# Four changes in a fused WKV, mixture-of-experts and FFN kernel: top-six routing, a Newton step in PSUM, the shared expert of batch 2, the order of the first part

### What is the reference?

```python
def _bi_wkv(r, k, v, w, u, time_emb):        # r = x, k = v = side, time_emb = cond
    tf = sigmoid(sum(time_emb, -1))[:, None, None]
    decay = exp(-exp(w))[None, :] * (0.5 + 0.5 * tf[:, :, 0])
    ek = exp(minimum(k, 30.0)); ekv = ek * v
    # forward and backward scans over time: a = a * decay + ekv, b = b * decay + ek
    euk = exp(minimum(u + k, 30.0))
    num = nf + nb - ekv + euk * v
    den = df + db - ek + euk
    return sigmoid(r) * (num / maximum(den, 1e-8)) * (0.8 + 0.2 * tf)

def _moe_infer(x, gate_w, w_gate, w_up, w_down):     # x [2048, 512], 64 experts
    scores = softmax(x @ gate_w.T)
    topk_w, topk_i = top_k(scores, 6)
    # the first 64 tokens of each expert, in token order, fill its slots: buf [E, 64, H]
    y = einsum('eci,eih->ech', silu(buf @ w_gate) * (buf @ w_up), w_down)
    return sum over the 6 of y[expert, slot] * (topk_w * valid)

x = x + _moe_infer(h0) + (silu(h0 @ sw_gate) * (h0 @ sw_up)) @ sw_down   # h0 = wkv of layer 0
x = x + (silu(h1 @ w_gate) * (h1 @ w_up)) @ w_down                       # h1 = wkv of layer 1
```

### What was edited?

It does five things.

1. Routing: the six largest probabilities are marked by replacing them with -1, and a compare and multiply turns the marks into keys. The index search, the one-hot tiles and their reduction are gone. Exponentials stay in PSUM, and one multiply with a broadcast replaces four.
2. The Newton step of the first part's ratio writes its result to PSUM (`seed`).
3. Gate and up of the shared expert for batch 2 move from the first part to the expert groups 0 to 5. Its down tiles follow, two per group, in groups 6 and 7, then gate and up of batch 3 in groups 8 to 13 and its first two down tiles in groups 14 and 15.
4. The last two down tiles of batch 3 come behind the last expert.
5. All engines have a new order in the first part; the passes over the keys begin earlier among the units. Rows of the shared expert for batches 2 and 3 leave by two small buffers, tile by tile.

```diff
@@ Newton step @@
-                V.scalar_tensor_tensor(out=den_inv, in0=den_inv, scalar=2.0, in1=seed[:, :],
+                V.scalar_tensor_tensor(out=seed[:, :], in0=den_inv, scalar=2.0, in1=seed[:, :],
                                        op0=ALU.subtract, op1=ALU.mult).then_inc(S["wkv_chain"], 1)
...
                 V.scalar_tensor_tensor(out=x0_of(b, unit % NJ)[:, :], in0=num[:, :], scalar=neg_scale[:, unit:unit + 1],
-                                       in1=den_inv, op0=ALU.mult, op1=ALU.mult).then_inc(S["wkv_ready"], 1)
+                                       in1=seed[:, :], op0=ALU.mult, op1=ALU.mult).then_inc(S["wkv_ready"], 1)
@@ routing @@
-                for tt in range(TT):
-                    ins = V.tensor_scalar(xrow[:, tt, C:XR], pexp[:, tt, :], prec[:, tt:tt + 1], None, ALU.mult)
-                ins.then_inc(S["p_ready"], 1)
+                V.tensor_tensor(xrow[:, :, C:XR], logit_bank[:, 0:TT * E].rearrange("p (t e) -> p t e", e=E),
+                                prec[:, :].rearrange("p (t o) -> p t o", o=1).to_broadcast([P, TT, E]), ALU.mult).then_inc(S["p_ready"], 1)
...
-                for tt in range(TT):
-                    ins = V.max_index(top8_i[:, tt, :], top8[:, tt, :], xrow[:, tt, C:XR])
-                ins.then_inc(chain, 1)
-                vec.wait_ge(chain, b * OPS + 2)
-                V.tensor_copy(top8_f[:, :, :], top8_i[:, :, :]).then_inc(chain, 1)
+                V.memset(top8[:, :, TOPK:8], -1.0).then_inc(S["top6_ready"], 1)
...
-                for half in range(2):
-                    at = slice(half * TT // 2, (half + 1) * TT // 2)
-                    vec.wait_ge(chain, b * OPS + 3 + 2 * half)
-                    V.tensor_tensor(onehot[:, :, :, :],
-                                    iota_e[:, :].rearrange("p (a b e) -> p a b e", a=1, b=1).to_broadcast([P, TT // 2, TOPK, E]),
-                                    top8_f[:, at, 0:TOPK].rearrange("p t (k o) -> p t k o", o=1).to_broadcast([P, TT // 2, TOPK, E]),
-                                    ALU.is_equal).then_inc(chain, 1)
-                    vec.wait_ge(chain, b * OPS + 4 + 2 * half)
-                    V.tensor_reduce(mkey[:, at, :], onehot[:, :, :, :].rearrange("p t k e -> p t e k"), AX_X,
-                                    ALU.add).then_inc(chain, 1)
-                vec.wait_ge(chain, b * OPS + 7)
+                vec.wait_ge(S["top6_ready"], b + 1)
                 for tt in range(TT):
-                    ins = V.tensor_scalar(mkey[:, tt, :], mkey[:, tt, :], key_col[:, b * TT + tt:b * TT + tt + 1], None, ALU.mult)
-                ins.then_inc(S["mask_ready"], 1)
+                    ins = V.match_replace(mkey[:, tt, :], top8[:, tt, :], xrow[:, tt, C:XR], -1.0)
+                ins.then_inc(S["chosen"], 1)
+                vec.wait_ge(S["chosen"], b + 1)
+                V.scalar_tensor_tensor(out=mkey[:, :, :], in0=mkey[:, :, :], scalar=0.0,
+                                       in1=key_col[:, b * TT:(b + 1) * TT].rearrange("p (t o) -> p t o", o=1).to_broadcast([P, TT, E]),
+                                       op0=ALU.is_lt, op1=ALU.mult).then_inc(S["mask_ready"], 1)
@@ TensorE: batch 2 leaves the first part (part of the new order) @@
             logits(3)
-            shared_gate_up(2, 0)
-            for tt in range(TT):
-                turn_rows(3, tt)
-            shared_gate_up(2, 1)
+            turn_rows(3, 0)
+            turn_rows(3, 1)
+            shared_down_rows(1, 2)
+            turn_rows(3, 2)
+            turn_rows(3, 3)
             turn_mask(3)
-            shared_gate_up(2, 2)
-            shared_gate_up(2, 3)
+            shared_down_rows(1, 3)
             turn_slots()
-            shared_gate_up(2, 4)
@@ TensorE: among the experts @@
+            def late(g, off):
+
+                if g < SM:
+                    late_gate_up(2, g, off)
+                elif g < SM + 2:
+                    if off != 1:
+                        late_down(2, 2 * (g - SM) + off // 2)
+                elif g < 2 * SM + 2:
+                    late_gate_up(3, g - SM - 2, off)
+                else:
+                    late_down(3, g - 2 * SM - 2, ((0, 1, 2), (3, 4), (5,))[off])
+
+            for n in range(E):
+                step(Expert(0, n), th=n >= 1, xt=n < E - 2, dn=n >= 2)
+                if n % 4 < 3:
+                    late(n // 4, n % 4)
             step(Expert(0, E), gu=False, xt=False)
             step(Expert(0, E + 1), gu=False, th=False, xt=False)
+            for tt in range(2, TT):
+                late_down(3, tt)
@@ VectorE: passes over the keys among the units (part of the new order) @@
             den_half(13)
-            num_half(13)
+            slot_rounds(0, 0, 1)
+            shared_h(1, 2)
+            slot_rounds(0, 1, 3)
+            num_half(13)
+            slot_rounds(0, 3, 4)
...
             logit_max(3)
-            slot_rounds(1, 0, 3)
+            slot_rounds(1, 4, 5)
             probabilities(3)
-            shared_h(2, 0)
+            slot_rounds(1, 5, 6)
             token_keys(3)
-            slot_rounds(1, 3, 7)
-            shared_h(2, 1)
-            slot_rounds(1, 7, 8)
+            slot_rounds(1, 6, 8)
             keep_best(1)
-            slot_rounds(2, 0, 4)
-            shared_h(2, 2)
-            slot_rounds(2, 4, 8)
+            slot_rounds(2, 0, 8)
```

More of the change, by code:

```diff
@@ L119, in adaln_ffn_kernel @@
             cond_sb = sb("cond_sb", [P, B, P], stack=early)
-            key_col, gate_sb = sb("key_col", [P, NT // P], stack=early), sb("gate_sb", [P, NJ * E], stack=early)
+            gate_sb = sb("gate_sb", [P, NJ * E], stack=early)
             xrow = sb("xrow", [P, TT, XR], stack=early)
-            passing = [sb(f"passing{n}", [P, T], stack=early) for n in range(5)]
-            x_sb = sb("x_sb", [P, 2, 2, T], stack=early)
-            nmax, psums = sb("nmax", [P, TT], stack=early), sb("psums", [P, TT], stack=early)
@@ L134, in adaln_ffn_kernel @@
-            empty_f = sb("empty_f", [P, E], stack=early)
             ek_odd = sb("ek_odd", [P, T], stack=early)
             side_third = sb("side_third", [P, T], stack=early)
+            x_sb = sb("x_sb", [P, 2, 2, T], stack=early)
+            passing = [sb(f"passing{n}", [P, T], stack=early) for n in range(2)]
+            sdn = sb("sdn", [P, SM, C], stack=early)
+            y_sh = sb("y_sh", [P, 2, C], stack=early)
+            passing += [sb(f"passing{n}", [P, T], stack=early) for n in range(2, 5)]
@@ L143, in adaln_ffn_kernel @@
+            nmax, psums = sb("nmax", [P, TT], stack=early), sb("psums", [P, TT], stack=early)
+            prec = sb("prec", [P, TT], stack=early)
+            tok_f, tok_h, empty_f = (sb(n, [P, E], stack=early) for n in ("tok_f", "tok_h", "empty_f"))
             den_inv = cond_sb[:, :, :].rearrange("p b t -> p (b t)")
@@ L297, in _ @@
                 sp.dma_start(sum_even[NT - 2 * T + tt * P:NT - 2 * T + (tt + 1) * P, :], y_sh[:, 0, :]).then_inc(S["zero_sent"], DMA)
[L298 to L301, removed]
+            first_summand(0)
+            load_ahead(3)
+            first_summand(1)
+            load_ahead(4)
+            first_summand(2)
+            load_ahead(5)
+            load_ahead(6)
+            load_gu(Expert(0, 0), first=True)
+            load_dn(Expert(0, 0), first=True)
+            load_ahead(7)
+            store_rows(0, 0)
             store_x0(0)
-            store_rows(0, 0)
-            load_ahead(7)
+            first_summand(3)
             store_rows(0, 1)
             load_ahead(8)
+            load_ahead(9)
+            load_gu(Expert(0, 1), first=True)
+            load_dn(Expert(0, 1), first=True)
+            load_ahead(10)
+            load_ahead(11)
+            load_ahead(12)
             store_rows(0, 2)
-            first_summand(0)
-            load_ahead(9)
+            store_x0(1)
+            sp.dma_start(sum_odd[NT:NT + CAP, :], x_rows[0:CAP, :]).then_inc(S["acc_init"], DMA)
+            load_gu(Expert(0, 2), first=True)
             store_rows(0, 3)
[L311 to L317, removed]
+            store_rows(1, 0)
+            load_dn(Expert(0, 2), first=True)
+            store_x0(2)
+            load_gu(Expert(0, 3), first=True)
+            store_rows(1, 1)
+            load_dn(Expert(0, 3), first=True)
+            store_rows(1, 2)
             sp.dma_start(sum_even[NT:NT + CAP, :], x_rows[0:CAP, :]).then_inc(S["acc_init"], DMA)
+            store_rows(1, 3)
             load_ahead(13)
-            store_x0(1)
-            for tt in range(TT):
-                store_rows(1, tt)
-            store_x0(2)
             load_side(0, 0, NU)
@@ L333, in expert_group, with store_late, late_group @@
                     load_dn(Expert(i, off))
[L335 to L339, removed]
+            def store_late(b, tt):
+                sp.wait_ge(S["sh_y_ready"], b * TT + tt + 1)
```

(229 more changed lines are left out.)

90 lines of the change are left out of this document (39 added, 51 removed).

### Where does the old version spend its time?

The page is one execution under the profiler, slowest core; times in us unless marked ns, Lnnn a source line. Parts: engine busy times, 40 slices in busy tenths (PEclk is TensorE's granted clock), DMA queues, the critical chain, the costliest instruction groups (busy, mean ns, idle before and its releaser), DMA issues.

```text
span 1270.4 us, 15843 instructions
## 1 busy us (share of the span) xinstructions
PE 1137.4 (90%) x5237; PEld 726.5 (57%) x5237; DVE 720.0 (57%) x1036; ACT 493.7 (39%) x870; POOL 432.0 (34%) x309
## 2 busy tenths in 40 slices
PE   2789788989999989889888299999999999999997
PEld 1334344434444444434343288878887888888886
DVE  7899998946546556444554343354434644464442
ACT  4464662123343333333333343363335333443331
POOL 6868772037667666556666100000000000000000
PEclk9889888989999999999998599999999999999999
DMA  4953312049999999999999733225322442224220
GB/s 139 342 214 113 142 65 71 37 150 354 360 354 357 366 365 361 358 354 355 353 362 351 243 135 100 99 75 210 121 99 75 150 182 100 100 75 144 91 72 34
DMA packets 67690, 254.98 MB, mean 201 GB/s; under 512 B 8080, under 2 KB 16528, under 8 KB 58832
## 3 DMA queue, kind: packets, MB, share of 16 engines
q1 hardware_dynamic: 55856, 236.36, 51.6%
q0 software_dynamic: 11776, 17.83, 6.3%
HBM read 230.57 MB, written 28.05 MB: 204 GB/s over the span
## 4 chain that ended last, share of the span: by engine, by line
PE 40%; DMA 10%; ACT 2%; issue 2%; POOL 2%; DVE 1%; SPq 0%; DVEq 0%; POOLq 0%; ACTq 0%
PE bank L1570 28%; PE bank L1583 12%; DMA side_sb<-in_side_u 7%; DMA acc_odd<-y_e,sidx_now 2%; DMA acc_even<-y_e,sidx_now 1%; ACT L789 1%; ACT gu_raw L795 1%; POOL wkv_tmp L407 1%; DMA wkv_tmp<-acc_odd 1%; ACT gu_raw L789 0%; ACT wkv_tmp L703 0%; POOL acc_even L488 0%; POOL acc_odd L488 0%; DVE wkv_tmp L956 0%; DVE gu_raw L1293 0%
## 5 line engine op out<-in xcount | busy, mean ns | idle before, releaser
L1570 PE MATMUL bank<-x1f_hi,dn_hi 128*128 128x512 f32 x512 | 200.7, 392 | 5.8 <-DVE x1f_lo L1285 3.2
L1465 PE MATMUL bank<-gu_raw,xs 128*64 128x352 f32 x1024 | 173.5, 483 | 29.5 <-DMA gu_raw<-in_moe_gu 28.7
L1570 PE MATMUL bank<-x1f_hi,dn_lo 128*128 128x512 f32 x512 | 199.7, 390 | 0.0
L1570 PE MATMUL bank<-x1f_lo,dn_hi 128*128 128x512 f32 x512 | 199.7, 390 | 0.0
L1259 DVE TENSOR_TENSOR gu_raw<-gu_raw,bank 128x512 f32<-128x512 f32 x64 | 44.0, 688 | 208.7 <-ACT gu_raw L812 208.7
L1465 PEld LDWEIGHTS bank<-gu_raw,xs 128*64 128x64 f32 x1024 | 71.1, 141 | 133.5 <-issue 86.0
L812 ACT ACTIVATE gu_raw<-bank 128x512 f32<-128x512 f32 x64 | 38.3, 598 | 259.2 <-PE bank L1570 259.2
L1570 PEld LDWEIGHTS bank<-x1f_hi,dn_hi 128*128 128x128 f32 x512 | 96.5, 188 | 28.7 <-ACT gu_raw L795 5.1
L1570 PEld LDWEIGHTS bank<-x1f_lo,dn_hi 128*128 128x128 f32 x512 | 96.5, 189 | 19.9
L1570 PEld LDWEIGHTS bank<-x1f_hi,dn_lo 128*128 128x128 f32 x512 | 96.4, 188 | 20.0
L1489 PE MATMUL bank<-dn_raw,hs 128*64 128x256 f32 (+1 forms) x768 | 99.6, 395 | 2.6 <-ACT hs L722 1.3
(11 more groups left out here) (165 smaller groups left out, 1946.1 us busy)
## 6 DMA issues: line engine op xcount, KB each, us to landing
gu_raw<-in_moe_gu SPq DMA_DIRECT2D x64, 1408.0 KB, 23.3
dn_raw<-in_ffn_w SPq DMA_DIRECT2D x64, 768.0 KB, 4.4
dn_raw<-in_moe_down SPq DMA_DIRECT2D x64, 512.0 KB, 21.4
dn_raw<-in_moe_tail SPq DMA_DIRECT2D x64, 192.0 KB, 23.4
side_sb<-in_side_u SPq DMA_DIRECT2D x27, 256.0 KB, 10.5
x_rows<-xrow SPq DMA_DIRECT2D x4, 1152.0 KB, 4.8
x_sb<-in_x_u SPq DMA_DIRECT2D x8, 512.0 KB, 3.8
acc_even<-y_sh SPq DMA_DIRECT2D x16, 256.0 KB, 6.4
```

Source lines behind the costliest of these rows:

```text
L1465: mm = pe.matmul(moe_bank[s][side * CAP:(side + 1) * CAP, 0:I], xs[:, s4, j, :], gu_raw[:, at:at + I], start=j == 0, stop=j == NJ - 1)
L1570: mm = pe.matmul(dst[:, :], w[:, s, at:at + P], x[c % 2][:, j * T:(j + 1) * T], start=j == 0 and n == 0, stop=j == NJ - 1 and n == 2)
```

### How long did it take before?

| What | Value |
|---|---|
| time, median of 3 runs | 1274.14 us (1273.16 to 1274.66) |
| the profiled execution's own time, and its span | 1272.3 us, 1270.4 us |
| busy: PE, DVE, ACT, POOL | 1137.4, 720.0, 493.7, 432.0 us |
| the slot lists are written (VectorE, L1172) | 259.19 us |
| first expert matmul | 267.9 us |
| first FFN matmul of the long run | 729.04 us |
| VectorE up to 290 us: index search L1005 | 3.2 us, and 1.2 us for its value loads |
| VectorE up to 290 us: cast L1008, key multiply L1026 | 0.7 us, 3.0 us |
| VectorE up to 290 us: product L946 into the other buffers | 8 times 874 ns |

### Faster or slower?

Change in run time: -4.0%.

The changed kernel takes 1223.15 us (median of 4 runs, 1219.55 to 1224.03) against 1274.16 us (4 runs); the ratio is 0.9595 with a 95% interval of 0.9575 to 0.9616, so 51 us less. The profiled execution's span fell from 1270.4 to 1217.7 us, by 52.7 us; that of the changed kernel belongs to its run of 1219.55 us, the lower end, so that differences of a few us between single stretches lie within the spread of the runs.

A forecast was written before the change was run, and what follows sets the result against it. VectorE was taken to bound the kernel to about 260 us, weight transfers to 706 us, then TensorE. Of 41 us removed, 8 become waits, leaving 33; less 3 given back, net 30 us: 1244 us, range 1231 to 1262.

The forecast's parts named there:

- VectorE sets the pace until the slot lists are written: First part, up to about 260 us: VectorE is the bound, busy 19.31 of 20 us in a typical slice.
- 33 us of routing: Four routings on VectorE ahead of the slot lists: about 42 us of operations leave, 9 us come in.
- 5 us of products behind the Newton step: First part, VectorE: the 1483 ns product should come down to the 874 ns of its other form, 8 times.
- 3 us of batch 2: First part, VectorE: about five products of batch 2, 0.67 to 0.69 us each, leave.
- I expect some 8 us of it to become waits: First part: of 41 us removed, some 8 us become VectorE waits for GpSimd, ScalarE and the longer PSUM chain.
- I give back 3 us for groups in which TensorE is full: Expert stage: transfers hide most of batch 2's 44 moved matmuls; full TensorE groups cost 3 us.
- The two down tiles behind the last expert: End of the expert stage: the two down tiles fall where TensorE mostly waits; no size given.
- The strongest way to slower: Expert groups: TensorE becomes the bound, fifteen take about 3 us more, front gains only 35 us; 1284 us, slower chance 0.05.
- the 33 us of the forecast itself: Front: after the waits, the experts were to start about 33 us earlier.

### Why the prediction fell short

The prediction was 1244 us with a range of 1231 to 1262 us, a gain of 30 us; the kernel took 1223.15 us, a gain of 51 us. The main cause of the gain is that VectorE, the engine that paces the first part, has 39.5 us less to do ahead of the experts' slot lists (234.99 to 195.46 us of busy time) and waits 7.8 us less there, so that the lists come at 212 us in place of 259. The rest of the kernel follows that shift. Of the 22.7 us that the profiled gain of 52.7 us exceeds the forecast by, 15.8 us lie in VectorE's waits and 7.3 us in the expert stage.

- **VectorE sets the pace until the slot lists are written: right.** With the new routing alone the kernel took 1244.4 us and the lists came 28.0 us earlier for 30.4 us less VectorE work; with the Newton step in PSUM as well, 1234.6 us and 7.1 us earlier for 7.3 us.
- **The work removed, forecast as 33 us of routing, 5 us of products behind the Newton step and 3 us of batch 2: 41 us, measured 39.5 us.** Made one after the other, the new routing takes off 30.4 us, the Newton step 7.3 us, the move of batch 2 1.6 us and the new order 0.3 us. The product was a little undersized: it came to 747 ns in all 16 uses, also in the form that had averaged 874 ns. Of batch 2 four products stood ahead of the lists, not five (16 of that operation before, 12 after).
- **"I expect some 8 us of it to become waits": this step failed, and it was off by 16 us.** VectorE's waits did not grow by 8 us but fell by 7.8 us. The new routing, the Newton step and the move of batch 2 together raised VectorE's idle time ahead of the lists from 24.5 to 25.9 us, by 1.4 us. The new order then took 9.3 us of it away, down to 16.6 us. The prediction gave the order of the first part no term at all. It took one slice of 20 us, in which VectorE is busy for 19.31 us, as typical, while up to the lists VectorE is idle for 24.5 of 259.5 us. The old waits can be read in the trace before the change: VectorE stood still for 4.1 us for the shared expert's activations and for 3.1 us for the last logits (waited for: us in total, times, longest us).

```profile
DVE h_sh L1033 <- ACT h_sh L587: 4.1, 4, 1.5
DVE passing L946 <- POOL wkv_tmp L455: 3.3, 6, 0.8
DVE nmax L982 <- PE bank L1381: 3.1, 1, 3.1
DVE wkv_tmp L927 <- ACT ek_odd L538: 1.3, 1, 1.3
```

With everything else changed and only the old order kept, the kernel took 1229.6 us and the lists came 9.6 us later at the same busy time.

- **"I give back 3 us for groups in which TensorE is full": not found.** The groups are full, 26.00 of 26 us, but the stage was 4.3 us shorter (461.15 to 456.82 us). With 33 of the 44 moved matmuls left out TensorE worked 19.4 us less, and the stage took 457.0 us. The transfers stay dense (DMA share 1.04 and 1.05 in these groups), and within a few us the moved work is free. A group with a gate-and-up tile took TensorE 25.6 us (its matmuls begin at 247.89 and again at 273.52 us), while the stage averages 28.6 us per group (456.82 us for 16). So TensorE ran ahead there and lost it again behind: from 410 to 435 us it was busy for 16.35 of 25 us, behind a store of late shared rows that took 21.28 us to land.
- **What the sum left out:** the gap between the slot lists and the first expert matmul fell from 8.4 to 6.7 us, since TensorE no longer had a tile of batch 2 in front of the gathered rows; the changed kernel in the old order shows 6.6 us as well.
- **The two down tiles behind the last expert:** they fall where TensorE waits for the sums, as forecast. That wait of TensorE fell from 19.2 to 7.6 us. The FFN starts 456.8 us after the first expert matmul, and its own length is 542.1 us in place of 541.4.

The strongest way to slower, TensorE as the bound of the expert groups, came true in one half only: TensorE is full there, and taking its work away still does not shorten the stage. Its sum, which ended at 1284 us, also let the front gain "only 35 us", which is more than the 33 us of the forecast itself.

The 4.3 us of the expert stage are not settled. The stage took 459.8 us with the routing alone, 458.0 with the Newton step, 458.9 in the old order and 456.8 in the end, at mean rates of 345 to 349 GB/s. Each is one execution, and the runs of the changed kernel spread over 4.5 us; no run isolated which transfer or store makes the difference.

### What carries over to other kernels?

Where one engine paces a stage that ends in a single result, add up its busy time up to that result and count removed work nearly whole (28.0 us of 30.4 and 7.1 of 7.3 here); then read its list of waits as a second budget, because a new order can take those back without removing any work. An engine that is full, and that the profile's chain names, need not set the length of a stage: leave part of its work out and see whether the stage gets shorter. Work that can wait is best moved into a stage where it does not, out of the part that one engine paces.

### What did the runs show of the hardware that was not expected?

VectorE and GpSimd can hold each other up, and the one that starts second pays. In the kernel before, the product with both tensors in SBUF has two durations. In all seven long cases (1.68 to 1.74 us) a GpSimd addition had begun at most 0.14 us ahead of it. In eight of the nine short ones (0.75 us) GpSimd's addition began 0.05 to 0.19 us behind it and then took 1.70 to 1.83 us itself, against 1.27 us undisturbed; in the ninth GpSimd was idle. One case of each (start us, us):

```profile
20.11 1.26 POOL L431 TENSOR_TENSOR wkv_tmp<-wkv_tmp 128x512 f32<-128x512 f32 x1
20.19 1.73 DVE L946 SCALAR_TENSOR_TENSOR passing<-wkv_tmp,neg_scale,cond_sb 128x512 f32<-128x512 f32 x1 [0.79 <-POOL wkv_tmp L455]
...
63.30 0.75 DVE L946 SCALAR_TENSOR_TENSOR lasting<-wkv_tmp,neg_scale,cond_sb 128x512 f32<-128x512 f32 x1
63.39 1.79 POOL L434 TENSOR_TENSOR wkv_tmp<-wkv_tmp 128x512 f32<-128x512 f32 x1
```

The instructions of that product and of the GpSimd addition in the first part of the kernel before (minimum, median and maximum in ns):

```profile
L946 DVE SCALAR_TENSOR_TENSOR passing<-wkv_tmp,neg_scale,cond_sb x8: 753/1732/1742, 20.2 to 155.1; 128x512 f32<-128x512 f32 x8
L946 DVE SCALAR_TENSOR_TENSOR lasting<-wkv_tmp,neg_scale,cond_sb x8: 750/752/1732, 49.7 to 211.3; 128x512 f32<-128x512 f32 x8
...
L434 POOL TENSOR_TENSOR wkv_tmp<-wkv_tmp x16: 1263/1620/1830, 12.6 to 203.3; 128x512 f32<-128x512 f32 x16
```

and of the changed kernel, where one input lies in PSUM:

```profile
L963 DVE SCALAR_TENSOR_TENSOR passing<-wkv_tmp,neg_scale,bank x8: 746/748/749, 20.7 to 129.0; 128x512 f32<-128x512 f32 x8
L963 DVE SCALAR_TENSOR_TENSOR lasting<-wkv_tmp,neg_scale,bank x8: 746/747/748, 47.5 to 179.2; 128x512 f32<-128x512 f32 x8
...
L450 POOL TENSOR_TENSOR wkv_tmp<-wkv_tmp x16: 1262/1270/1277, 13.1 to 167.6; 128x512 f32<-128x512 f32 x16
```

With an input in PSUM the long durations are gone on both engines, though they still run side by side. The change of that one operand, on top of the new routing, made the slot lists 7.1 us earlier. The routing's old multiplies of 64 elements look like the same kind: in three batches four of them took 3.47 to 3.89 us beside GpSimd, in the last, with GpSimd idle, 0.74 us. That makes 12.0 of the routing's 41.8 us; no run tested these multiplies by themselves. The Trainium skill, "GPSIMD Engine Reference", section "1. Specifications", states that GpSimd shares its SBUF interfaces with VectorE and that they contend where a VectorE instruction has two SBUF inputs or runs in a two-port mode. The traces agree for the product with two SBUF inputs: 1732 ns where it ran second, against 747 ns with one input in PSUM.
